# A new order of work in the prologue and the first four steps of a five-layer gated graph network

## The edit

- Tile 0's node parts are no longer made by a DMA transpose: its nodes are loaded from `x` at the start instead of at step 12, and scaled and split on ScalarE (`node_high`) and VectorE (`node_low`).
- Tiles 1 to 4 are loaded into `raw` tiles. Their high parts are made from these in one operation (`raw_high`), and GpSimd makes the scaled fp32 state (`pool_start`).
- The batch of scales for tiles 2 to 4 is parted into one for tile 2 and one for tiles 3 and 4; the latter moves into step 1.
- In steps 0 to 3 the aggregation belongs to its own step, after `r_state`; all state products come ahead of the aggregate's products. VectorE splits g first in these steps.
- The folds of layers 1 to 4 and their splits come later; six transposes whose result nobody reads are put around `aggregate(0)`.

```diff
-    BATCHES = [(0, 1), (1, 2), (2, 5), (5, 8), (8, 11), (11, 14), (14, 16)]
+    BATCHES = [(0, 1), (1, 2), (2, 3), (3, 5), (5, 8), (8, 11), (11, 14), (14, 16)]
...
-    ADJACENCY = {0: 2, 1: 3, 2: 4, 9: 5, 10: 6, 11: 7, 14: 8, 15: 9, 16: 10, 27: 11, 28: 12, 31: 13, 33: 14, 34: 15}
-    FOLD = {2: 2, 4: 3, 6: 4}
-    FOLD_HIGH = {3: 2, 5: 3, 7: 4}
-    FOLD_LOW = {4: 2, 6: 3, 8: 4}
...
+    ADJACENCY = {9: 5, 10: 6, 11: 7, 14: 8, 15: 9, 16: 10, 27: 11, 28: 12, 31: 13, 33: 14, 34: 15}
+    FOLD = {6: 2, 8: 3, 10: 4}
+    FOLD_HIGH = {0: 1, 7: 2, 9: 3, 11: 4}
+    FOLD_LOW = {4: 1, 8: 2, 10: 3, 12: 4}
+
+    RAMP = 4
+    RAW = range(1, LANES)
+    IDLE_TURNS = 3
...
             load_adjacency(0)
+            load_nodes(0)
             load_x(2)
+            load_adjacency(1)
             load_x(3)
-            load_adjacency(1)
             load_x(4)
-            for t in range(2, LANES):
-                load_adjacency(t)
-            for step in range(SPLIT):
-                to_nodes(step)
+            load_adjacency(2)
+            to_nodes(1)
+            load_adjacency(3)
+            load_adjacency(4)
+            to_nodes(2)
             for s in range(END + 1):
-                if s + SPLIT < STEPS:
+                if s < 3:
+                    to_nodes(s + 3)
+                elif s + SPLIT < STEPS:
                     to_nodes(s + SPLIT)
                 if s in LOAD_X:
...
-                pe.wait_ge(s_node[b], 16 * BUF_USES[step])
+                if step == 0:
+                    pe.wait_ge(s_nlo, 1)
+                else:
+                    pe.wait_ge(s_node[b], 16 * BUF_USES[step])
...
                 b, l = buf(s), LAYER[s]
                 h = hi(h_parts[b]), lo(h_parts[b])
                 g = g_hi[s % 2][:, :], g_lo[s % 2][:, :]
-                pe.wait_ge(s_hlo, done(s))
-                if s >= 1:
-                    pe.wait_ge(s_rsig, done(s - 1))
-                three_pass(P_r, gate(whh_hi, GR), gate(whh_lo, GR), *h, True, False)
-                if s >= 1:
-                    pe.wait_ge(s_t, done(s - 1))
-                three_pass(P_hn, gate(whh_hi, GN), gate(whh_lo, GN), *h, True, True).then_inc(s_hn, 1)
-                if TILE[s] == 0:
-                    pe.wait_ge(s_ulo, l + 1)
-                pe.wait_ge(s_glo, done(s))
-                three_pass(P_r, gate(u_hi[l], GR), gate(u_lo[l], GR), *g, False, True).then_inc(s_r, 1)
-                if s + 1 < STEPS:
-                    aggregate(s + 1)
-                if s in TURN_EARLY:
-                    turn(TURN_EARLY[s])
-                if s >= 1:
-                    pe.wait_ge(s_zsig, done(s - 1))
-                three_pass(P_z, gate(whh_hi, GZ), gate(whh_lo, GZ), *h, True, False)
-                if s >= 2:
-                    pe.wait_ge(s_h, done(s - 2))
-                three_pass(P_in[s % 2], gate(u_hi[l], GN), gate(u_lo[l], GN), *g, True, True).then_inc(s_in, 1)
-                three_pass(P_z, gate(u_hi[l], GZ), gate(u_lo[l], GZ), *g, False, True).then_inc(s_z, 1)
+                def r_state():
+                    pe.wait_ge(s_hlo, done(s))
+                    if s >= 1:
+                        pe.wait_ge(s_rsig, done(s - 1))
+                    three_pass(P_r, gate(whh_hi, GR), gate(whh_lo, GR), *h, True, False)
+
+                def n_state():
+                    if s >= 1:
+                        pe.wait_ge(s_t, done(s - 1))
+                    three_pass(P_hn, gate(whh_hi, GN), gate(whh_lo, GN), *h, True, True).then_inc(s_hn, 1)
+
+                def z_state():
+                    if s >= 1:
+                        pe.wait_ge(s_zsig, done(s - 1))
+                    three_pass(P_z, gate(whh_hi, GZ), gate(whh_lo, GZ), *h, True, False)
+
+                def r_aggregate():
+                    if TILE[s] == 0:
+                        pe.wait_ge(s_ulo, l + 1)
+                    pe.wait_ge(s_glo, done(s))
+                    three_pass(P_r, gate(u_hi[l], GR), gate(u_lo[l], GR), *g, False, True).then_inc(s_r, 1)
+
+                def n_aggregate():
+                    if s == 1:
+                        pe.wait_ge(s_peaks, 4)
+                    if s >= 2:
+                        pe.wait_ge(s_h, done(s - 2))
+                    three_pass(P_in[s % 2], gate(u_hi[l], GN), gate(u_lo[l], GN), *g, True, True).then_inc(s_in, 1)
+
+                def z_aggregate():
+                    three_pass(P_z, gate(u_hi[l], GZ), gate(u_lo[l], GZ), *g, False, True).then_inc(s_z, 1)
+
+                r_state()
+                if s < RAMP:
+                    if s == 1:
+                        pe.wait_ge(s_peaks, 3)
+                    if s >= 1:
+                        aggregate(s)
+                    n_state()
+                    z_state()
+                    if s == 1:
+                        spread(P_in[1], 3)
+                    r_aggregate()
+                    if s == RAMP - 1:
+                        aggregate(s + 1)
+                    n_aggregate()
+                    z_aggregate()
+                else:
+                    n_state()
+                    r_aggregate()
+                    if s + 1 < STEPS:
+                        aggregate(s + 1)
+                    if s in TURN_EARLY:
+                        turn(TURN_EARLY[s])
+                    z_state()
+                    n_aggregate()
+                    z_aggregate()
                 if s in FOLD:
                     pe.wait_ge(s_ulo, FOLD[s])
                     fold(P_T, FOLD[s])
                 if s in SPREAD:
-                    if SPREAD[s] == 3:
+                    if SPREAD[s] == 4:
                         pe.wait_ge(s_ulo, LAYERS)
                     else:
...
+            spread(P_z, 1)
             fold(P_in[1], 0)
             fold(P_T, 1)
-            spread(P_z, 1)
-            pe.wait_ge(s_peaks, 2)
-            spread(P_z, 2)
+
+            for _ in range(IDLE_TURNS):
+                nc.tensor.transpose(graph(P_T, 3), ident[:, :], ident[:, :])
             aggregate(0)
+            spread(P_agg[1], 2)
+            for _ in range(IDLE_TURNS):
+                nc.tensor.transpose(graph(P_T, 3), ident[:, :], ident[:, :])
             pe.wait_ge(s_whh_lo, 1)
             pe.wait_ge(s_wpeaks, 1)
-            pe.wait_ge(s_peaks, 3)
+            pe.wait_ge(s_peaks, 2)
...
+            def raw_high(t):
+                act.wait_ge(s_sigmas, BATCH_OF[t] + 1)
+                nc.scalar.activation(hi(h_parts[t]), raw[t][:, :], ACT.Copy, scale=scale[:, t, SIG:SIG + 1]).then_inc(s_hhi, 1)
+
+            def node_high(t):
+                act.wait_ge(s_nodes[t], 16)
+                act.wait_ge(s_sigmas, BATCH_OF[t] + 1)
+                nc.scalar.activation(hi(h_nodes[t]), nodes[t][:, :], ACT.Copy, scale=scale[:, t, SIG:SIG + 1]).then_inc(s_nhi, 1)
...
+            node_high(0)
             act.wait_ge(s_omega, 1)
             nc.scalar.activation(whh_hi[:, :], whh_sb, ACT.Copy, scale=omega[:, :]).then_inc(s_whh_hi, 1)
             fold_high(P_in[1], 0)
-            scaled_start(1)
-            state_high(1)
-            scaled_start(2)
-            state_high(2)
+            raw_high(1)
             aggregate_high(0)
-            fold_high(P_T, 1)
-            scaled_start(3)
-            scaled_start(4)
+            raw_high(2)
             act.wait_ge(s_bias, 1)
             for s in range(STEPS):
                 if s >= 1:
                     z_gate(s - 1)
+                    if s < RAMP:
+                        aggregate_high(s)
                     n_gate(s - 1)
-                if s + SPLIT < STEPS:
+                if s in (1, 2):
+                    raw_high(s + 2)
+                if RAMP - 1 <= s < STEPS - SPLIT:
                     state_high(s + SPLIT)
                 r_gate(s)
-                if s + 1 < STEPS:
+                if s == 2:
+                    state_high(5)
+                if RAMP - 1 <= s < STEPS - 1:
                     aggregate_high(s + 1)
                 if s in FOLD_HIGH:
...
+            def node_low(t):
+                dve.wait_ge(s_nhi, t + 1)
+                nc.vector.scalar_tensor_tensor(out=lo(h_nodes[t]), in0=nodes[t][:, :], scalar=scale[:, t, SIG:SIG + 1],
+                                               in1=hi(h_nodes[t]), op0=ALU.mult, op1=ALU.subtract).then_inc(s_nlo, 1)
+
+            def raw_low(t):
+                dve.wait_ge(s_hhi, t + 1)
+                dve.wait_ge(s_hlo, t)
+                nc.vector.scalar_tensor_tensor(out=lo(h_parts[t]), in0=raw[t][:, :], scalar=scale[:, t, SIG:SIG + 1],
+                                               in1=hi(h_parts[t]), op0=ALU.mult, op1=ALU.subtract).then_inc(s_hlo, 1)
...
-            w_chained(nc.vector.tensor_scalar(w_bound[:, :], w_bound[:, :], 2.0 ** -60, None, ALU.max), 3)
+            nc.vector.tensor_tensor(w_bound[:, :], w_bound[:, :], w_peaks[:, 1:2], ALU.max).then_inc(s_wchain, 1)
+            peaks_of(P_z, 1)
+            dve.wait_ge(s_wchain, 2)
```

(94 more changed lines are left out.)

## The computation

```python
A = (adj != 0).astype(x.dtype)
h = x
for l in range(5):
    m = h @ weight[l]
    agg = jnp.einsum('bij,bid->bjd', A, m)
    gi = agg @ w_ih.T + b_ih          # split into i_r, i_z, i_n
    gh = h @ w_hh.T + b_hh            # split into h_r, h_z, h_n
    r, z = sigmoid(i_r + h_r), sigmoid(i_z + h_z)
    n = tanh(i_n + r * h_n)
    h = (1 - z) * n + z * h
out = layernorm(x + h * mask[..., None])
```

## Where the time went without the edit

| what | before |
|---|---|
| time, median of 3 runs (range) | 392.32 us (392.22 to 392.66) |
| time of the profiled execution | 391.95 us |
| its span | 389.4 us |
| TensorE matmul busy | 364.2 us, 94% of the span |
| VectorE busy | 315.1 us, 81% |
| ScalarE busy | 288.3 us, 74% |
| GpSimd busy | 241.3 us, 62% |
| longest single waits of TensorE | for `peak` 4.4 us and 2.8 us, for `w_peak` 2.2 us, for `A` 1.4 us |

### Profiler output for the unedited kernel

The page is one execution under the profiler, slowest core; times in us unless marked ns, Lnnn a source line. Parts: engine busy times, 40 slices in busy tenths (PEclk is TensorE's granted clock), DMA queues, the critical chain, the costliest instruction groups (busy, mean ns, idle before and its releaser), DMA issues.

```text
span 389.4 us, 6838 instructions
## 1 busy us (share of the span) xinstructions
PE 364.2 (94%) x2173; PEld 189.4 (49%) x2173; DVE 315.1 (81%) x624; ACT 288.3 (74%) x492; POOL 241.3 (62%) x265
## 2 busy tenths in 40 slices
PE   3599999999999999999999999999999999999950
PEld 1255555555555555555555555555555555555520
DVE  7767779989889878888778887778887888877786
ACT  2577776778878778888887777787888767776753
POOL 1455554457565567656756466887766645588673
PEclk9699999999999999999999999999999999999995
DMA  8765444665455554455522332254433223334314
GB/s 242 159 116 129 109 109 108 128 123 131 109 116 129 116 128 109 110 121 127 106 54 56 65 73 55 54 114 95 92 83 55 54 56 73 64 56 111 93 41 135
DMA packets 119250, 38.94 MB, mean 100 GB/s; under 512 B 85680, under 2 KB 119088, under 8 KB 119216
## 3 DMA queue, kind: packets, MB, share of 16 engines
q1 hardware_dynamic: 118688, 38.26, 46.2%
q10 hardware_dynamic: 528, 0.26, 0.2%
HBM read 13.34 MB, written 4.19 MB: 45 GB/s over the span
## 4 chain that ended last, share of the span: by engine, by line
PE 89%; DVE 4%; POOL 3%; issue 2%; DMA 1%; ACT 0%; SPq 0%; DVEq 0%; ACTq 0%; POOLq 0%
PE P_r L317 9%; PE P_r L318 9%; PE P_r L319 9%; PE P_z L319 9%; PE P_z L318 9%; PE P_z L317 9%; PE P_agg L329 5%; PE P_agg L331 5%; PE P_hn L318 4%; PE P_hn L319 4%; PE P_hn L317 4%; PE P_in L319 4%; PE P_in L318 4%; PE P_in L317 4%; PE P_T L345 1%
## 5 line engine op out<-in xcount | busy, mean ns | idle before, releaser
L787 POOL TENSOR_TENSOR e_sb<-z_sb,hT 128x512 f32<-128x512 f32 x80 | 101.8, 1272 | 121.6 <-ACT z_sb L425 121.6
L425 ACT ACTIVATE z_sb<-P_z,bias_rz,scale 128x512 f32<-128x512 f32 x80 | 62.2, 778 | 69.1 <-PE P_z L319 69.0
L792 POOL TENSOR_TENSOR h_parts<-hT,h_parts 128x512 f16<-128x512 f32 x80 | 92.6, 1158 | 16.6 <-ACT h_parts L455 15.8
L548 DVE SCALAR_TENSOR_TENSOR t_sb<-P_hn,scale,r_sb 128x512 f32<-128x512 f32 x80 | 60.1, 751 | 47.2 <-ACT r_sb L434 47.0
L533 DVE SCALAR_TENSOR_TENSOR P_in<-z_sb,P_in 128x512 f32<-128x512 f32 x80 | 55.6, 694 | 18.0 <-ACT P_in L439 17.6
L434 ACT ACTIVATE r_sb<-P_r,bias_rz,scale 128x512 f32<-128x512 f32 x80 | 62.3, 778 | 7.2 <-PE P_r L319 5.1
L439 ACT ACTIVATE P_in<-P_in,columns_sb,scale 128x512 f32<-128x512 f32 x80 | 59.7, 746 | 4.1 <-DVE P_in L554 3.2
L540 DVE SCALAR_TENSOR_TENSOR hT<-P_in,scale,e_sb 128x512 f32<-128x512 f32 x80 | 59.4, 742 | 0.3 <-POOL e_sb L787 0.3
L559 DVE TENSOR_TENSOR g_lo<-P_agg,g_hi 128x512 f16<-128x512 f32 x80 | 54.5, 681 | 1.6 <-ACT g_hi L446 1.6
L554 DVE TENSOR_TENSOR P_in<-P_in,t_sb 128x512 f32<-128x512 f32 x80 | 55.3, 691 | 0.0
L455 ACT CAST h_parts<-hT 128x512 f16<-128x512 f32 x80 | 48.9, 611 | 0.1
(11 more groups left out here) (108 smaller groups left out, 690.0 us busy)
## 6 DMA issues: line engine op xcount, KB each, us to landing
hT<-in_xT SPq DMA_DIRECT2D x16, 256.0 KB, 3.2
adj_sb<-in_adj SPq DMA_DIRECT2D x16, 256.0 KB, 3.9
nodes<-in_x SPq DMA_DIRECT2D x16, 256.0 KB, 3.1
out_h<-nodes SPq DMA_DIRECT2D x15, 256.0 KB, 2.5
h_nodes<-h_parts SPq DMA_TRANSPOSE x80, 3.1
w_sb<-in_w_T SPq DMA_DIRECT2D x1, 384.0 KB, 3.4
wT_sb<-in_weightT SPq DMA_DIRECT2D x1, 320.0 KB, 4.1
out_h<-nodes ACTq DMA_DIRECT2D x1, 256.0 KB, 2.7
```

The source lines that it names most:

```text
L425: nc.scalar.activation(z_sb[step % 2][:, :], P_z[:, :], ACT.Sigmoid, bias=column(bias_rz, 1), scale=scale_col(step, OUT)).then_inc(s_zsig, 1)
L548: nc.vector.scalar_tensor_tensor(out=t_sb[step % 2][:, :], in0=P_hn[:, :], scalar=scale_col(step, BHN), in1=r_sb[step % 2][:, :], op0=ALU. ...
L787: nc.gpsimd.tensor_tensor(e_sb[step % 2][:, :], z_sb[step % 2][:, :], hT[TILE[step]][:, :], ALU.mult).then_inc(s_e, 1)
L792: nc.gpsimd.tensor_tensor(lo(h_parts[buf(step)]), hT[TILE[step]][:, :], hi(h_parts[buf(step)]), ALU.subtract).then_inc(s_hlo, 1)
```

## A guess before measuring

The prediction took TensorE as the limit from step 0 on and VectorE ahead of it. Step 4 was to start 2.8 us earlier, carried to the end: 392.3 - 2.8 = 389.5 us, range 388.2 to 391.3 us.

## Timing with the edit

The edit saved 0.59% of the run time.

| what | before | after |
|---|---|---|
| time, median (range, 5 runs each) | 392.66 us (392.22 to 393.24) | 390.63 us (390.17 to 392.22) |
| ratio after to before, 95% interval | | 0.9941 (0.9923 to 0.9960) |
| time of the profiled execution, its span | 391.95 us, 389.4 us | 390.26 us, 388.5 us |
| TensorE matmul busy | 364.2 us, 94% | 364.1 us, 94% |
| VectorE, ScalarE, GpSimd busy | 315.1, 288.3, 241.3 us | 317.1, 287.0, 247.4 us |

The account below looks back on a forecast made before the run.

Parts of the forecast that it names:

- Faster, 389.5 us, 388.2 to 391.3: Whole kernel: time predicted at 389.5 us, between 388.2 and 391.3; chance 0.82 of faster by over 0.2%.
- TensorE is the limit from step 0 on: Step 0 to the end: TensorE works nearly without a gap and carries step 4's 2.8 us lead to the end.
- Ahead of step 0 VectorE is the limit: From 12 to 16 us: VectorE, busy 3.93 of 4 us, holds back step 0; taking work off it starts step 0 earlier.
- `whh_lo` near 13.5 us, g's low part near 16, step 1 near 18: Start: `whh_lo` ends near 13.5 instead of 14.3 us, g's low part near 16 (18.77), step 1 starts near 18 (22.7).
- The extra transposes help the clock: Ahead of step 0: three state products and the extra transposes should let TensorE keep its clock; no separate size given.
- In steps 1 to 3 TensorE waits 0.4 to 0.6 us each for the split of g: Steps 1 to 3: waits for ScalarE's and VectorE's split cost 0.4 to 0.6 us each, beside step 1's 0.4 us spread.
- A gain of 4.7 us at step 1: Step 1 starts near 18 us instead of 22.7; part is given back in steps 1 to 3, leaving 2.8 us.
- The fold that moves to step 6 saves nothing: The fold that stood inside steps 0 to 3 moves to step 6, with no saving.
- The strongest way to the other side: Steps 1 to 3: waits lower the clock, each step 2 us longer, time near 395 us; chance of slower 0.09.

## Review

### Why the prediction was right, and where steps of it missed

The main cause of the outcome: TensorE gets tile 0's node parts early, from nodes that were loaded, and so neither waits for a DMA transpose nor falls to half speed behind that wait. With the transpose put back and all else kept as changed, the kernel took 394.27 us, 0.25% more than the kernel before that ran beside it (393.22 us), while the changed kernel took 0.59% less (390.63 against 392.66 us). With the transpose put back and the wait for it filled by idle transposes on TensorE it took 392.71 us, 0.14% less (393.41 us beside it). By these ratios the loaded nodes are worth 3.3 us: 1.8 us are the wait and 1.5 us the clock.

The loaded nodes pay only together with VectorE's new order. In the kernel before, the transpose was issued at 9.51 us and landed 5.4 us later, at about 14.9 us, and A was ready at 15.14 us. Taking away either of the two alone would have moved the first aggregation little; that is read from these times, as no run loads the nodes and keeps the old order.

- *Faster, 389.5 us, 388.2 to 391.3.* Measured were 390.63 us. Direction and range hold; the middle is 1.1 us too low.
- *TensorE is the limit from step 0 on, so what the start gains is carried to the end.* Right: 1.52 us of lead at step 4, a moved fold left out, are 1.52 us at the last matmul of step 79.
- *Ahead of step 0 VectorE is the limit, and work taken off it brings the early start.* Only half of it: the prediction counted the loaded nodes as 0.7 us more for VectorE, and nowhere the DMA transpose that they replace. With the transpose put back, VectorE had A and `whh_lo` ready by 12.2 us as well, but TensorE's first aggregation waited until 13.39 us, and nothing of the gain was left.
- *`whh_lo` near 13.5 us, g's low part near 16, step 1 near 18.* All came earlier: 12.53, 14.50 and 16.73 us. `whh_lo` took 0.60 instead of 1.35 us, and VectorE's other work fitted in with less loss than assumed.
- *The extra transposes help the clock.* Missed. Without them the kernel took 390.12 us, the same within the intervals, and step 0's matmuls followed each other by 0.22 us as well. There the matmuls of the first aggregation already ran at full pace, less than half a microsecond behind the last fold.
- *In steps 1 to 3 TensorE waits 0.4 to 0.6 us each for the split of g, and does a spread of 0.4 us.* The spread came as forecast (0.39 us), and the split cost less (0.17, 0.48 and 0.35 us, together 1.00). The step that failed is that nothing else was to hold TensorE there: it waited 0.48 us for A of tile 1, 0.46 us for the r gate of step 1, and 1.47 us in step 3 for tile 4's node parts, all in all 3.41 instead of 1.2 to 1.8 us. Of the 1.47 us, GpSimd's scaling took 1.75 us there (1.57 to 2.25 elsewhere) ahead of a transpose of 3.1 us, and A ended only 0.5 us before the node parts. With both made earlier the kernel took 389.17 us; with the node parts alone 390.21.
- *A gain of 4.7 us at step 1, less some 1.5 us of waits and the spread of 0.4, is 2.8 us at the end.* Measured: 5.80 - 3.41 - 0.39 - 0.44 = 1.56 us, against the 1.52 us found at step 79. The 0.44 us stand nowhere in the prediction: the aggregation of step 1 leaves step 0, which is part of the gain at step 1, and has to be done in step 1. The start brought 1.1 us more than forecast and the waits took 1.9 us more, so that the range holds in part by luck. The time fell by 2.03 us and not by 1.52: some 0.6 us of that lie outside the span of the instructions, for which the prediction has no term.
- *The fold that moves to step 6 saves nothing.* Right: its 0.65 us are in the lead at step 4 (2.17 us) and no longer in that at step 79 (1.52 us). The forecast start of step 4, 36.33 - 2.8 = 33.5 us, still has the fold in it; without it, it would be near 32.9, against the 34.00 us measured.
- *The strongest way to the other side, a clock that falls again in steps 1 to 3.* It did not come: the granted clock reads 1.00 from 16 to 38 us. Such a fall did come in step 0 when the DMA transpose was put back and TensorE waited 1.99 us.

### What to carry to other kernels

Ahead of a stage in which one engine is the limit, look for the first operand that must travel by DMA: if the same data can be had by a plain load that nothing precedes, it is worth an extra split on two engines, as soon as the other operands come early too. A gap on TensorE ahead of that stage is paid twice, once as a wait and once as half speed behind it; idle matmuls only help where such a gap is left. And when a schedule is made tighter, list all releasers of the first aggregation or matmul of each step with their end times: taking away the last of them buys only the distance to the one before.

### What the runs showed of the hardware that was not expected

The recorded clock can't be read at the start of a program. It is 1.00 for the first 12 us of the kernel before, but in its chain of waits the same fold of two matmuls advances the work by 1.28 us there and 0.65 us later:

```profile
8.01 1.28 PE P_in L356 x2
...
31.36 0.65 PE P_T L356 x2
```

So TensorE begins at the lower of its two levels (1.2 and 2.4 GHz); in the changed kernel the pace doubles between 12.2 and 12.8 us (from 0.107 us for a matmul of 128 columns to 0.216 us for one of 512), while TensorE works on from the folds through the first aggregation. The Trainium skill says the same of the start ("TensorE: Matmul & The Clock Gate", section "Part 1: The HAM clock gate"): "the default state is throttled, and activity releases the throttle". The trace's pace, half at first and full after some work, agrees with it.

VectorE's conversion of A waits for a whole operation of GpSimd. It takes 0.42 us alone. In the changed kernel, tile 4's took 1.12 us, its timeline:

```profile
30.14 1.26 POOL L882 TENSOR_TENSOR e_sb<-z_sb,hT 128x512 f32<-128x512 f32 x1
...
30.57 1.12 DVE L632 TENSOR_SCALAR A<-adj_sb 128x512 f16<-128x512 f32 x1
...
31.37 1.34 POOL L890 TENSOR_TENSOR h_parts<-hT,h_parts 128x512 f16<-128x512 f32 x1
```

It ends 0.29 us after the GpSimd operation that ran when it began (31.69 against 31.40), and the next GpSimd operation then takes 1.34 instead of 1.16 us. With tile 4's low part on VectorE the conversion ended 0.28 us after GpSimd's operation as well. The Trainium skill names the cause ("SBUF — State Buffer", section "SBUF: two separate sides"): the two engines share a pair of ports, which one of them holds for a whole instruction while the other waits. The 0.28 and 0.29 us agree with that; no run here took GpSimd's operation away. But the rule does not fit every pair of operations, as the timeline of the run with tile 0's DMA transpose put back shows:

```profile
15.43 1.57 POOL L891 TENSOR_SCALAR hT<-raw,scale 128x512 f32<-128x512 f32 x1 [0.79 <-DVE scale L667]
...
16.13 0.75 DVE L644 SCALAR_TENSOR_TENSOR h_parts<-raw,scale,h_parts 128x512 f16<-128x512 f32 x1 [0.19 <-ACT h_parts L517]
```

This split of VectorE runs wholly inside a scaling of GpSimd, and neither takes longer than it did at best in the other runs. For this pair no such wait is seen, and the measurement decides.
